# Three misc banks in part of the second batch, and the value bias folded into the output bias

## What was changed

The bias bv is the same for all keys, and the softmax weights sum to one, so bv can be added after the attention: bo becomes bo + bv @ Wo, computed once in batch 0 by two new misc steps, `bvT` (slot 7) and `bvWo` (slot 10). The value steps become plain copies and are done by ScalarE; in batches 1 to 3 ScalarE waits there, by name, for the last reader of the old values. The load of bv moves from SyncE's queue to the front of GpSimd's, and GpSimd's addition of bo waits for `bvWo`. The three misc banks take turns until slot 18 of batch 1.

```diff
-                   (5, "xnT0", 0, 1), (9, "xnT0", 0, 2), (11, "q", 0, 1), (13, "q", 0, 2),
+                   (5, "xnT0", 0, 1), (7, "bvT", 0, 0), (9, "xnT0", 0, 2), (10, "bvWo", 0, 0), (11, "q", 0, 1), (13, "q", 0, 2),
...
-    SCALAR_KINDS = ("ctxT", "kT", "maskT", "onT")
+    SCALAR_KINDS = ("ctxT", "kT", "maskT", "onT", "v")
...
-            alone = len(before) + sum(len(at_slot[0, slot]) for slot in range(SLOTS))
+            alone = len(before) + sum(len(at_slot[b, slot]) for b in range(2) for slot in range(SLOTS)
+                                      if b == 0 or slot < UP_SLOTS[0])
...
-                for dst, src in ((wv[:, :], Wv), (bv_all[:, :], rows(bv, P))):
-                    sp.dma_start(dst, src).then_inc(w_in, 16)
+                sp.dma_start(wv[:, :], Wv).then_inc(w_in, 16)
...
-                for dst, src in ((bo_all[:, :], rows(bo, P)), (b2_rows[:, :], b2), (sim_rows[:, :], sim), (wp[:, :], Wp),
+                for dst, src in ((bv_all[:, :], rows(bv, P)), (bo_all[:, :], rows(bo, P)), (b2_rows[:, :], b2), (sim_rows[:, :], sim), (wp[:, :], Wp),
...
-                pool.wait_ge(wrest_in, 16 * 6)
+                pool.wait_ge(dve_took, by_vector[number["bvWo", 0, 0]])
                 nc.gpsimd.tensor_tensor(xs[:, :, :], xs[:, :, :], bov, ALU.add).then_inc(bo_added, 1)
...
+                    elif kind == "bvT":
+                        pe.wait_ge(wrest_in, 16 * 7)
+                        last = nc.tensor.transpose(misc[:, 0:P], bv_all[:, :], ident[:, :])
+                    elif kind == "bvWo":
+                        pe.wait_ge(dve_took, by_vector[number["bvT", 0, 0]])
+                        last = nc.tensor.matmul(misc[:, 0:D], bv_cols[:, :], wo[:, :], start=True, stop=True)
...
+                    elif kind == "v":
+                        c0, c1 = 4 * i, min(4 * i + 4, NCH)
+                        k = KEYS[c1 - 1]
+                        w = c1 - c0
+                        if b > 0:
+
+                            act.wait_ge(pv_done, b * SLOTS - NCH + c1)
+                        nc.scalar.activation(vals[0:k, c0:c1, :, 0:HD].rearrange("p c h d -> p (c h) d"),
+                                             misc[0:k, 0:w * D].rearrange("p (h d) -> p h d", d=HD),
+                                             ACT.Copy).then_inc(act_took, 1)
...
-                    elif kind == "v":
-                        c0, c1 = 4 * i, min(4 * i + 4, NCH)
-                        k = KEYS[c1 - 1]
-                        w = c1 - c0
-                        bvv = bv_all[0:k, :].rearrange("p (h d) -> p h d", d=HD)
-                        bvv = bass.AP(bvv.tensor, bvv.offset, [list(bvv.ap[0]), [0, w]] + [list(d) for d in bvv.ap[1:]])
-                        nc.vector.tensor_tensor(vals[0:k, c0:c1, :, 0:HD],
-                                                misc[0:k, 0:w * D].rearrange("p (c h d) -> p c h d", c=w, d=HD),
-                                                bvv, ALU.add).then_inc(dve_took, 1)
+                    elif kind == "bvT":
+                        nc.vector.tensor_copy(bv_cols[:, :], misc[:, 0:P]).then_inc(dve_took, 1)
+                    elif kind == "bvWo":
+
+                        dve.wait_ge(wrest_in, 16 * 7)
+                        nc.vector.tensor_tensor(bo_all[:, :], bo_all[:, :], misc[:, 0:D], ALU.add).then_inc(dve_took, 1)
```

More of the change, by code:

```diff
@@ L178, in layer @@
         bv_all, bo_all = sb("bv_all", [P, D]), sb("bo_all", [P, D])
+        bv_cols = sb("bv_cols", [P, P])
         bias_rows = sb("bias_rows", [EF + 2, D])
@@ L678, in misc_step @@
                         if b == 0:
-                            pe.wait_ge(w_in, 16 * 2)
+                            pe.wait_ge(w_in, 16)
                         pe.wait_ge(act_took, by_scalar[number["ctxT", b, NK4 - 1]])
@@ L699, in misc_step @@
                         last = nc.tensor.transpose(misc[:, 0:E], sim_rows[:, :], ident[0:E, 0:E])
+                    elif kind == "bvT":
[4 more added lines that the diff above has]
+                        last = nc.tensor.matmul(misc[:, 0:D], bv_cols[:, :], wo[:, :], start=True, stop=True)
                     elif kind == "WpT":
-                        pe.wait_ge(wrest_in, 16 * 6)
+                        pe.wait_ge(wrest_in, 16 * 7)
                         last = nc.tensor.transpose(misc[:, 0:D], wp[:, :], ident[:, :])
@@ L1270, in norm_sim @@
                 def norm_sim():
-                    dve.wait_ge(wrest_in, 16 * 6)
+                    dve.wait_ge(wrest_in, 16 * 7)
                     link(nc.vector.reciprocal(tiny[:, 1:2], tiny[:, 0:1]))
@@ L1414, in _ @@
                 for n, (kind, b, i) in enumerate(before):
-                    if kind == "v" and i == 0:
-                        dve.wait_ge(w_in, 16 * 2)
                     misc_step(n, kind, b, i)
```

## The computation

```python
h = layernorm(x)
q, k, v = h @ Wq + bq, ctx @ Wk + bk, ctx @ Wv + bv
attn = softmax(q @ k.T / sqrt(128) + mask * -1e9)       # by head
x = x + (attn @ v) @ Wo + bo
h = layernorm(x)
gate = l2norm(h @ Wp.T) @ l2norm(sim).T / temperature   # 8 experts, top 2, softmax
x = x + sum_e comb[e] * (gelu(h @ W1[e] + b1[e]) @ W2[e] + b2[e])
```

## The kernel as it stood

| engine | busy us of the span | share |
|---|---|---|
| TensorE (PE) | 390.3 | 90% |
| VectorE (DVE) | 359.4 | 82% |
| ScalarE (ACT) | 314.5 | 72% |
| GpSimd (POOL) | 78.9 | 18% |

### Its profile

One profiled execution on the slowest core, in us unless ns is written; L12 is line 12 of the kernel. 1 busy time (PEld: TensorE's weight loads), 2 busy tenths in 40 slices (PEclk: granted clock), 3 DMA queues, 4 the chain that ended last, 5 costly groups with the idle time before them and its releaser, 6 DMA issues. The chain is left out here.

```text
span 436.1 us, 9656 instructions
## 1 busy us (share of the span) xinstructions
PE 390.3 (90%) x3758; PEld 227.1 (52%) x3758; DVE 359.4 (82%) x592; ACT 314.5 (72%) x405; POOL 78.9 (18%) x152
## 2 busy tenths in 40 slices
PE   7787986887978989999998999999989999988897
PEld 6574322233433655654664555554745466457687
DVE  3869899798788899998888899988989988955533
ACT  2428876587767799688977899588976897792542
POOL 6422152570000112900000205700000000001000
PEclk9989979599899999999999999999999999999999
DMA  6655489915335000054351000143300000000000
GB/s 149 179 148 132 87 272 208 241 29 141 71 78 142 2 2 2 8 128 88 65 126 60 2 2 2 31 84 74 68 21 2 0 2 2 3 2 12 2 0 14
DMA packets 25472, 29.16 MB, mean 67 GB/s; under 512 B 4182, under 2 KB 19532, under 8 KB 25428
## 3 DMA queue, kind: packets, MB, share of 16 engines
q1 hardware_dynamic: 23408, 24.99, 24.1%
q0 software_dynamic: 1488, 3.25, 3.4%
q10 hardware_dynamic: 532, 0.32, 0.2%
HBM read 16.61 MB, written 1.84 MB: 42 GB/s over the span
## 5 line engine op out<-in xcount | busy, mean ns | idle before, releaser
L1289 DVE TENSOR_TENSOR tiles<-score,maskT 128x1024 f32<-128x1024 f32 (+1 forms) x208 | 248.1, 1217 | 23.3 <-PE score L764 20.4
L979 ACT ACTIVATE tiles<-tiles 128x1024 f32<-128x1024 f32 (+1 forms) x208 | 209.4, 1051 | 19.1 <-DVE tiles L1289 17.9
L815 PE MATMUL pv<-tiles,vals 128*9 128x256 f32 (+1 forms) x1664 | 114.1, 394 | 0.9 <-DVE osum L1349 0.8
L764 PE MATMUL score<-qstack,kstack 51*128 51x256 bf16 (+1 forms) x832 | 83.5, 282 | 16.8 <-DVE tiles L1289 16.8
L764 PEld LDWEIGHTS score<-qstack,kstack 51*128 51x128 bf16 (+1 forms) x832 | 25.0, 97 | 85.8 <-issue 43.7
L852 PE MATMUL ffn<-w,hid 128*128 128x128 f32 x512 | 64.6, 280 | 2.1 <-DVE xs L1375 1.3
L842 PE MATMUL ffn<-xn2T,w 128*128 128x256 f32 x256 | 64.3, 391 | 0.5 <-DVE xs L1375 0.5
L852 PEld LDWEIGHTS ffn<-w,hid 128*128 128x128 f32 x512 | 59.8, 192 | 6.8 <-issue 3.3
L815 PEld LDWEIGHTS pv<-tiles,vals 128*9 128x9 f32 (+1 forms) x1664 | 36.0, 91 | 47.8 <-issue 22.2
L842 PEld LDWEIGHTS ffn<-xn2T,w 128*128 128x128 f32 x256 | 45.3, 190 | 11.8 <-issue 3.9
L988 ACT ACTIVATE hid<-ffn,bias_cols 128x256 f32<-128x256 f32 x64 | 26.7, 468 | 31.2 <-PE ffn L842 29.9
(11 more groups left out here) (199 smaller groups left out, 297.7 us busy)
## 6 DMA issues: line engine op xcount, KB each, us to landing
mask_nat<-in_mask_Bx1xSxS_ff_dram SPq DMA_DIRECT2D x24, 256.0 KB, 4.0
kstack<-kpart SPq DMA_DIRECT2D x64, 75.0 KB
kstack<-kpart SPq DMA_DIRECT2D x64, 50.0 KB
ctx_nat<-in_ctx_dram SPq DMA_DIRECT2D x12, 256.0 KB, 3.5
w<-in_L_ffn_W_dram SPq DMA_DIRECT2D x1, 2048.0 KB, 11.8
kstack<-kpart SPq DMA_DIRECT2D x60, 25.0 KB
q_three<-hid POOLq DMA_DIRECT2D x4, 192.0 KB, 3.8
qstack<-q_three POOLq DMA_DIRECT2D x2, 288.0 KB, 10.1
```

What stands on the lines that cost most here:

```text
L764: last = nc.tensor.matmul(to[0:k, a * BANK + j * S:a * BANK + (j + 1) * S], kstack[rt, pair, ch * P:ch * P + k], qstack[rt, b, pair], star ...
L815: last = nc.tensor.matmul(pv[32 * j:32 * j + HD + 1, 0:S], vals[0:k, ch, 4 * hg + j, :], tiles[0:k, g % NB, at:at + S], start=(ch == 0), s ...
L979: nc.scalar.activation(tiles[0:k, g % NB, :], tiles[0:k, g % NB, :], ACT.Exp).then_inc(exp_done, 1)
L1289: return nc.vector.tensor_tensor(tiles[0:k, buffer, :].rearrange("p (h s) -> p h s", h=4), scores[0:k, :].rearrange("p (h s) -> p h s", h= ...
```

## A guess before measuring

No engine was taken to bound batch 1's first slots, where one misc bank stalls TensorE; TensorE has no slack starting batches 2 and 3. 4.5 + 1.3 - 4.7 = 1.1 us saved: 439.4 becomes 438.2 us, range 434.5 to 441.5.

## On the chip

New time over old: 0.9857, so faster.

The changed kernel took 435.33 us, the kernel before 440.76 us (medians of 22 runs each), 5.4 us less. The ratio, which leaves out slow executions (seven of the changed kernel's 22, at mean granted clocks of 0.953 to 0.961), is 0.9857, 95% interval 0.9836 to 0.9879: 6.3 us faster (0.0143 x 440.76), 5.3 to 7.2 us by the interval. Forecast were 1.1 us.

What follows compares the result with a forecast made beforehand.

Steps and rivals of the forecast that it cites:

- Batch 0: Batch 0, VectorE busy 71.7 of 77.9 us: three value steps leave it, 1.6 us, less about 0.3 for bias steps: 1.3 gained.
- Batch 1: Batch 1's first slots, 106.5 to 142 us: bank waits removed and value steps leaving VectorE save about 4.5 us together.
- three waits of TensorE for the one misc bank: Batch 1's first slots: TensorE held up 1.97, 1.01 and 0.78 us until the bank is emptied; three banks remove 3.8 us.
- VectorE's relief: Batch 1's first slots: value steps leave VectorE, back to back from 112 to 125 us; 0.7 us of them counted.
- The queue on ScalarE: Start of batches 2 and 3: values queue behind Gelus and table load; TensorE loses 1.5 and 0.8 us per batch, 4.7 in all.
- strongest way to a slower kernel: Batches 2 and 3: exps also delayed, TensorE loses 4 us per batch; half of batch 1's gain arrives; about 444 us.
- the chances: Whole kernel: 0.36 faster by over 0.5%, 0.46 within 0.5%, 0.18 slower.

## Review

### Why the prediction was wrong

The main cause, about half of the 6.3 us, is the end of the run: 3.05 us lie behind the last instruction of the trace, and the forecast had no term for them. Inside the traced span the stages changed by about 1.4 us, near the 1.1 us forecast. The remaining 1.9 us or so of the 6.3 us are in no stage that a trace shows; they go with the granted clock and stay open.

**The missing term, the step that failed.** The forecast added up changes inside the span and took the rest of the measured time over unchanged. The kernel before took 4.55 us more than its traced span, the changed one 1.50 us. Neither the PSUM banks nor ScalarE's copying makes this difference: with the banks alone it stayed at 4.4 to 4.9 us, and the fills below took it away without either. The kernel ends in a branch over code that is not taken; the change removes 14 instructions that VectorE runs, and with that VectorE's final branch moves from instruction 967 to 953. At 967 one more block of instructions is fetched after the end of the span, 3.8 us after it in the kernel before and 3.4 to 4.2 us in the other traces, and the run ends 3 us later. Sixteen fills without a use, placed where VectorE waits anyway, took the same 3 us from the kernel before (time minus span 4.58 to 1.53 us, medians), and 14 of them in the changed kernel brought them back (4.38 us). The page before gave a profiled execution of 440.75 us over a span of 436.1 us, and the forecast did not ask what filled the difference. The Trainium skill, "Runtime: NRT & Kernel Launch", section "Instruction fetch mechanics", says that a taken branch to code that is not held forces a fetch before the engine can go on. The trace agrees in kind, with a fetch 3.4 to 4.2 us after the span in the kernels with the long end, and the runs put its price at 3.05 us; that the late fetch is one that this branch forces is a reading, and no run shows it.

**Batch 0, forecast 1.3 us, not seen.** The forecast took three value steps from VectorE there. Batch 1 began at 107.0 to 109.7 us in six traces without this part of the change and at 108.4 to 109.8 us in five with it: no gain, though a scatter of nearly 3 us could hide one.

**Batch 1, right in mechanism, too small.** The forecast took three waits of TensorE for the one misc bank, 3.8 us, and 0.7 us of VectorE's relief: 4.5 us. From part 1 of the batch's values to its first expert unit, slot 19, the changed kernel takes 5.3 us less (22.2 us instead of 27.5 us, at a granted clock of 1.00). With the banks alone it took 4.7 us less, with the values moved alone 0.6 us: the two add up, and the term for the banks was the one too small. In the kernel before, TensorE also waited twice more until ScalarE had emptied the bank:

```profile
128.41 0.66 PE L670 MATMUL misc<-ident,ctx_nat 128*128 128x128 f32 x4 [0.47 <-ACT osum L959]
...
135.17 1.12 PE L676 MATMUL misc<-ctxT,wk 128*128 128x512 f32 x2 [0.32 <-ACT ctxT L923]
```

With these the waits are 4.55 us, nearly the 4.7 us that the banks gave. The Trainium skill, "Perfetto Trace Analysis", section "Matmuls", advises that independent groups of matmuls rotate through different PSUM banks, so that emptying one overlaps the next group. This case's 4.7 us agree.

**The queue on ScalarE, right, a little too large.** The forecast was that the value copies, behind four Gelus and a table load, would hold TensorE up for 1.5 and 0.8 us at the start of batches 2 and 3, 4.7 us in all. The trace shows waits of TensorE's weight loads of 1.40 and 0.60 us for exactly these copies, and the stretches that hold them are longer by 1.9 us in batch 2 and 2.1 us in batch 3, 3.9 us together before rounding. With these copies back on VectorE the kernel took 433.08 us instead of 438.23 us, more than the 3.9 us, as the clock was higher too. The 4 us per batch that the forecast named as its strongest way to a slower kernel did not come.

**The sum inside the span.** 5.3 us gained and 3.9 us given back make 1.4 us where the forecast had 5.8 - 4.7 = 1.1. That the two sums are so near is partly luck: batch 0's 1.3 us are not seen, batch 1 gave 0.8 us more, the queue cost 0.8 us less. The changed kernel with 14 fills shows the same: its span is 1.8 us shorter than that of the kernel before (434.3 us against 436.1 us) in a trace with nearly the same granted clocks (0.88, 0.94, 1.00, 0.91 and 1.00 in the stretches that end at 106, 136, 318, 336 and 430 us, against 0.89 and then the same). Over its ten runs the median span was 437.05 us against 436.6 us, so a gain of this size does not stand out from what the clock does.

**What the clock did.** The changed kernel's span ran from 430.2 us at a mean granted clock of 0.98 to 440.4 us at 0.957. At 0.98 it is 3.4 us shorter than that of the kernel before, at 0.953 to 0.962 only 0.1 us (medians 439.2 us and 439.3 us), and in a second series, of four runs, it gained 1.4 us (436.7 against 438.1). In the trace of that series TensorE stood still for 1.9 us at 322.7 us, waiting for VectorE's masked scores, and was granted 0.50 and 0.67 from 324 to 336 us; the kernel before, after the same 1.9 us, had 0.72 and 1.00, and the changed kernel with the late copies back on VectorE, after the same wait again, 1.00. So this wait alone does not decide it. Why the same program is granted more in one execution than in another stays open, and so does how much of the 3.3 us that the first comparison leaves inside the span (6.3 - 3.05) is owed to it. No trace shows the changed kernel at 0.98.

**The range.** 434.5 to 441.5 us held the median of 435.33 us by luck: more than half of the 5.4 us between the medians came from the end of the kernel, to which the sum, and with it the likeliest time of 438.2 us and the chances, was blind.

### What to carry to other kernels

Subtract the traced span from the measured time in every run, before explaining a difference by what the trace shows: here about half of a gain of 6.3 us stood there, and tiny do-nothing instructions in an idle stretch moved it by 3 us in either direction. When work is handed to an engine with idle time on average, look at what stands before it in that engine's order: 0.57 us of copying behind four Gelus cost TensorE 1.2 to 1.4 us. When waits for a bank are added up, take all of them: three of five gave 3.8 us, all five 4.55 us, and three banks saved 4.7 us. Compare two traces between the same two steps, not by the time since the start: with the banks alone slot 19 came 5.35 us earlier, which also holds what batch 0 and the clock had given and taken before; between the same two steps it was 4.7 us.

### What had not been expected of the hardware

The end of a run depends on where the last code of an engine lies: 3.7 to 5.0 us after the span with VectorE's final branch at instruction 967, 1.4 to 2.0 us at 953, 959 and 983. Moving code that is not taken by 28 instructions, on ScalarE or VectorE, changed nothing; moving ScalarE's running code by 16 changed nothing. With the branch at 983 a block on the same queue is fetched about 7.6 us before the end of the span, while the engine still works. Which places in the code bring the late fetch, and why it comes over 3 us after the span, was not tried. After the same wait of 1.88 us in batch 3, present in all eleven traces, TensorE was granted between 0.72 and 1.00 from 318 to 336 us.
